# Attention with score products on 64-row halves of the array, two sets of query and key operands, tokens turned a batch ahead, and two queues for the operands

## The diff under test

The operands of a head now stand in one half of the array's rows only: row 63 of a half holds the maximum, and a product reads 64 rows (63 for the maxima). A product for the maxima of one head is issued next to a product for the exponentials of a head of the other half, and their masks likewise; a mask is now two products of 64 rows. `qx` is half as large, and `kx` and `qx` exist twice, for even and odd batches, as does `extended_qk`. Projections are ordered query, key, query, key, so that the loads of the first half can start after two of them. Keys are loaded through SyncE's queue and queries through GpSimd's. The pieces of a head's maxima are taken longest first. Tokens are turned in the output part of the batch two ahead. The routed outputs of batches 1 to 3 are loaded and summed inside the attention instead of before it. The loop over batches is written out. Some semaphores of DMAs are shared by the two feed-forward layers, and the 16-bit mask and identity are written by GpSimd's DMAs instead of ScalarE.

```diff
-PEAK_ROW = P - 1
+PEAK_ROW = P // 2 - 1
...
-        mask_b = keep("mask_b", [P, 2, P], BF16)
-        ident_b = keep("ident_b", [P, P], BF16)
+        mask_b = keep("mask_b", [P, 2, 2, P], BF16)
+        ident_b = keep("ident_b", [P, 2, P], BF16)
...
+def mix_tokens(dve, nc, tokens, both, weights, mixed_upto, mix_done, tokens_done):
+
+    for i in range(TT):
+        nc.vector.scalar_tensor_tensor(tokens[:, i, :], both[:, i, 0:D], weights[:, 0, i:i + 1], tokens[:, i, :],
+                                       ALU.mult, ALU.add).then_inc(mix_done, 1)
+    for i in range(TT):
+        dve.wait_ge(mix_done, mixed_upto + i + 1)
+        last = nc.vector.scalar_tensor_tensor(tokens[:, i, :], both[:, i, D:2 * D], weights[:, 1, i:i + 1],
+                                              tokens[:, i, :], ALU.mult, ALU.add)
+    last.then_inc(tokens_done, 1)
...
-                for c in range(NCH):
+                for c in range(1 if first else NCH):
...
-        kx = [sb(f"kx{u}", [P, UH, S], F32R) for u in range(2)]
-        qx = [sb(f"qx{u}", [P, 2 * UH, S], F32R) for u in range(2)]
+        kx = [[sb(f"kx{v}{u}", [P, UH, S], F32R) for u in range(2)] for v in range(2)]
+        qx = [[sb(f"qx{v}{u}", [P, UH, S], F32R) for u in range(2)] for v in range(2)]
...
-        extended_qk = nc.dram_tensor("extended_qk", (4, P, 3, S), F32).ap()
...
+        extended_qk = nc.dram_tensor("extended_qk", (2, 4, P, 3, S), F32).ap()
...
+        def bank_tokens(b, k):
+
+            return psum[:, {0: (BANK_M, BANK_M + 1), 1: (BANK_LATE, BANK_CTX)}.get(b, (BANK_CT[0], BANK_OUT[0]))[k], :]
...
+        def landing_of(c):
+
+            at = {1: 0, 2: 4 * off[TT], 3: 8 * off[TT] - 2 * TT * D}[c]
+            return probs[:, :, :].rearrange("p s c -> p (s c)")[:, at:at + 2 * TT * D].rearrange("p (a b) -> p a b", b=2 * D)
...
-            with eng.Fori(0, B - 2) as b:
+        ORDER = (0, 2, 1, 3)
+
+        def extend(eng, w, b, u, t):
+
+            feats = slice(UH * HD * u, UH * HD * (u + 1))
+            rows = slice((P // 2) * t, (P // 2) * t + ALIBI_ROW)
+            dst, n = ((kx[b % 2][u][rows], 2 + t), (qx[b % 2][u][rows], t))[w]
+            eng.dma_start(dst.bitcast(F32), extended_qk[b % 2, n, feats].rearrange("(h d) g c -> (d g) h c", d=HD))\
+                .then_inc(extended[w][u], 16)
+
+        def bodies(body):
+
+            for b in range(B):
+                body(b, min(B - 1 - b, 2))
 
...
+                for c in range(1, NCH):
+                    sp.dma_start(landing_of(c), mixed[c * 2 * S:(c + 1) * 2 * S, :]
+                                 .rearrange("(i p w) d -> p i (w d)", p=P, w=2)).then_inc(landed[c - 1], 16)
...
+                def store_and_extend(b):
+                    if b >= 2:
+                        sp.wait_ge(late_scores, (b - 1) * H)
                     for t in range(2):
-                        rows = slice((P // 2) * t, (P // 2) * t + ALIBI_ROW)
-                        for dst, n in ((kx[u][rows], 2 + t), (qx[u][rows, t * UH:(t + 1) * UH], t)):
-                            sp.dma_start(dst.bitcast(F32), extended_qk[n, feats].rearrange("(h d) g c -> (d g) h c", d=HD))\
-                                .then_inc(extended[u], 16)
-
-                store(0)
-                sp.wait_ge(split_stored, STORED)
-                for u in range(2):
-                    sp.wait_ge(aug_loaded[u], 5 * 16)
-                    extend(u)
+                        for p in (2 * t, 2 * t + 1):
+                            store(b, p)
+                        sp.wait_ge(split_stored, (b * 4 + 2 * t + 2) * STORED)
+                        if b < 2 and t == 0:
+                            sp.wait_ge(aug_loaded[b][0], 6 * 16)
+                        extend(sp, 0, b, 0, t)
+
...
-                        store(b + 1)
-                        sp.wait_ge(split_stored, (b + 2) * STORED)
-                        sp.wait_ge(late_scores, b * H + U2)
-                        extend(0)
-                        sp.wait_ge(late_scores, b * H + H)
-                        extend(1)
...
+                        store_and_extend(b + 1)
+                        sp.wait_ge(peak_placed, (b * 2 + 2) * PLACED)
+                        extend_second(b + 1)
...
+                def extend_queries(b):
+                    if b >= 2:
+                        pool.wait_ge(late_scores, (b - 1) * H)
...
+                    for t in (1, 0):
+                        extend(pool, 1, b, 1, t)
...
+                        extend_queries(b + 1)
+                        pool.wait_ge(peak_placed, (b * 2 + 2) * PLACED)
+                        extend_second_queries(b + 1)
...
+                        peak_row = slice((P // 2) * t + PEAK_ROW, (P // 2) * t + PEAK_ROW + 1)
+                        act.dma_start(qx[(n - 1) // 2 % 2][u][peak_row, :, :].bitcast(F32).rearrange("p h (i c) -> p (h i) c", c=P),
+                                      neg_peak[t * UH * TT:(t + 1) * UH * TT, :].bitcast(F32)).then_inc(peak_placed, 16)
...
+                    rows = slice((P // 2) * t, (P // 2) * t + PEAK_ROW)
+                    keys = max(256, (i + 1) * P)
+                    pe.matmul(psum[:, bank, col:col + keys], qx[q // 2 % 2][u][rows, j, i * P:(i + 1) * P],
+                              kx[q // 2 % 2][u][rows, j, 0:keys],
+                              start=col == 0, stop=False, skip_group_check=True)
...
+                def add_masks(*places):
+
+                    last = {}
+                    for h in range(2):
+                        for t, out, which in places:
+                            last[t] = pe.matmul(out, ident_b[half_of(t), h, :], mask_b[half_of(t), h, which, :], start=False,
+                                                stop=h == 1, skip_group_check=True)
+                    return last
...
+                def first_maxima(k, n):
+
+                    banks = [wait_ring(0, 0, 2 * len(PIECES) * (k // 2) + 2 * n + t) for t in range(2)]
+                    for i, col in PIECES[n]:
+                        for t in range(2):
+                            max_score(0, 0, k + t, banks[t], i, col)
+                    for i, col in PIECES[n]:
+                        last = add_masks(*[max_diagonal(k + t, banks[t], i, col) for t in range(2)])
+                    for t in range(2):
+                        last[t].then_inc(piece_done, 1)
+
...
+                def late_and_early(b, s):
+
+                    wait_early(b, s + 1)
+                    wait_late(b, s)
+                    for n in range(2):
+                        exp_score(b, s + 1, n)
+                        exp_score(b, s, 2 + n)
+                    for n in range(2):
+                        last = add_masks(exp_diagonal(s + 1, n), exp_diagonal(s, 2 + n))
+                    last[s % 2].then_inc(late_scores, 1)
+                    last[(s + 1) % 2].then_inc(early_scores, 1)
...
+                def both_early(b, s, u, q, k):
+
+                    for n in range(2):
+                        i = TT - 1 - n
+                        bank = wait_ring(u, q, len(PIECES) * k + n)
+                        if n == 0:
+                            wait_early(b, s)
+                        max_score(u, q, k, bank, i, 0)
+                        exp_score(b, s, n)
+                        last = add_masks(max_diagonal(k, bank, i, 0), exp_diagonal(s, n))
+                        last[k % 2].then_inc(piece_done, 1)
+                    last[s % 2].then_inc(early_scores, 1)
+
+                def both_late(b, s, u, q, k):
+
+                    n = 2
+                    bank = wait_ring(u, q, len(PIECES) * k + n)
+                    wait_late(b, s)
+                    for m, (i, col) in enumerate(PIECES[n]):
+                        max_score(u, q, k, bank, i, col)
+                        exp_score(b, s, 2 + m)
+                    for m, (i, col) in enumerate(PIECES[n]):
+                        last = add_masks(max_diagonal(k, bank, i, col), exp_diagonal(s, 2 + m))
+                    last[k % 2].then_inc(piece_done, 1)
+                    last[s % 2].then_inc(late_scores, 1)
 
                 def contexts(b, g):
 
...
-                        max_scores(1, b * 2 + 1, k, ALL[:-1])
+                            both_early(b, k + 1, 1, b * 2 + 1, k)
...
-                        if ahead and k < KD + 4:
-                            preparation(b + 1, k, turn_tokens, project)
...
+                            both_late(b, k + 1, 1, b * 2 + 1, k)
+                        else:
+                            max_scores(1, b * 2 + 1, k, 2)
+                        if ahead and k < 4:
+                            project(b + 1, k)
...
+                            late_and_early(b, U2 + k)
+                            if k == 5:
+                                contexts(b, 2)
...
+                        if ahead == 2 and i == TT - 1:
+                            for k in range(KD):
+                                turn_tokens(b + 2, k)
...
```

(60 more changed lines are left out.)

338 lines of the change are left out of this document (189 added, 149 removed).

## What the kernel has to compute

```python
def attention(x, Wqkv, b_qkv, Wout, b_out):      # 16 heads of 16
    qkv = x @ Wqkv.T + b_qkv
    q, k, v = jnp.split(qkv, 3, axis=-1)         # each to (B, S, H, hd)
    scores = jnp.einsum('bqhd,bkhd->bhqk', q, k) * scale
    scores = scores + alibi_bias(H, S)[None, :, None, :]
    scores = jnp.where(causal, scores, -1e9)
    p = jax.nn.softmax(scores, axis=-1)
    return jnp.einsum('bhqk,bkhd->bqhd', p, v).reshape(B, S, D) @ Wout.T + b_out

x = x + 0.5 * ffn(layernorm(x))      # 2 shared experts and the best 2 of 8, combined by weight
x = x + attention(layernorm(x))
x = x + 0.5 * ffn(layernorm(x))
```

## Baseline

| | |
|---|---|
| median of 3 runs | 773.02 us (771.66 to 774.13) |
| profiled execution | 771.69 us, span 769.9 us |
| mean granted TensorE clock | 0.897 |
| TensorE busy | 606.9 us (79%) |
| VectorE busy | 409.7 us (53%) |
| ScalarE busy | 291.8 us (38%) |
| first operation of the attention | at 225.4 us |
| first maximum scores | at 256.5 us |
| first exponential scores, last ones | at 274.0 us, at 533.8 us |
| TensorE busy from 230 to 550 us | 261 us of 320 |

### Profiler output for the unedited kernel

How to read it: one execution, slowest core, us unless ns; L and a number is a source line. 1 busy time by engine, 2 the same in 40 slices (tenths; PEclk the granted TensorE clock), 3 DMA queues, 4 the chain that set the end, 5 groups by cost and what they waited for, 6 DMA issues and landing times. The chain is left out here.

```text
span 769.9 us, 12412 instructions
## 1 busy us (share of the span) xinstructions
PE 606.9 (79%) x4106; PEld 486.0 (63%) x4106; DVE 409.7 (53%) x1016; ACT 291.8 (38%) x691; POOL 273.2 (35%) x253
## 2 busy tenths in 40 slices
PE   3899689999224678799789979898489985999960
PEld 3688478899113455566466737664378875999950
DVE  6638534544376657455654536470582592444426
ACT  3362236555101044335342435256145331555530
POOL 4373777777127100100100000000046448777740
PEclk9999979999658789899989998999769996999985
DMA  8430233533527716151705270500043201333328
GB/s 240 152 88 20 64 96 104 170 105 104 211 69 227 123 38 184 29 83 53 181 11 83 83 165 1 84 1 2 27 121 103 57 10 56 103 103 104 103 81 315
DMA packets 50597, 76.18 MB, mean 99 GB/s; under 512 B 6528, under 2 KB 28896, under 8 KB 50528
## 3 DMA queue, kind: packets, MB, share of 16 engines
q1 hardware_dynamic: 42352, 54.74, 26.9%
q0 software_dynamic: 7808, 20.61, 8.7%
q10 hardware_dynamic: 384, 0.13, 0.1%
HBM read 46.23 MB, written 29.10 MB: 98 GB/s over the span
## 5 line engine op out<-in xcount | busy, mean ns | idle before, releaser
L1531 DVE TENSOR_REDUCE peak<-psum 128x1 f32<-128x128 f32 (+3 forms) x256 | 112.2, 485 | 87.0 <-PE psum L1349 82.6
L1346 PE MATMUL psum<-kx,qx 127*128 127x256 f32 (+2 forms) x256 | 89.7, 410 | 15.8 <-DMA qx<-extended_qk 14.7
L1268 ACT ACTIVATE probs<-psum 128x896 f32<-128x896 f32 x64 | 58.7, 917 | 54.8 <-PE psum L1373 54.7
L1370 PE MATMUL psum<-qx,kx 128*128 128x512 f32 (+1 forms) x128 | 45.0, 435 | 24.1 <-DMA qx<-neg_peak 20.6
L449 POOL TENSOR_TENSOR b_wglo<-raw,b_wghi 128x704 fp32r<-128x704 f32 x1 | 1.7, 1684 | 173.8 <-ACT b_wghi L517 173.8
L1346 PEld LDWEIGHTS psum<-kx,qx 127*128 127x128 f32 x256 | 47.0, 205 | 18.8 <-issue 14.9
L1231 POOL TENSOR_TENSOR x<-x,bo 128x1024 f32<-128x1024 f32 (+1 forms) x4 | 9.4, 2340 | 131.6 <-DVE xt L166 131.6
L117 PE MATMUL psum<-b_eguhi,b_xnlo 128*128 x156 | 49.2, 357 | 3.1 <-issue 1.6
L117 PE MATMUL psum<-a_eguhi,a_xnlo 128*128 x156 | 49.0, 356 | 3.2 <-issue 1.8
L1349 PE MATMUL psum<-mask_b,ident_b 128*128 128x128 bf16 x256 | 49.7, 236 | 0.0
L1399 PE MATMUL psum<-probs,vx 128*32 128x128 f32 (+3 forms) x512 | 38.3, 449 | 1.7 <-DVE peak L1531 1.7
(11 more groups left out here) (352 smaller groups left out, 1860.6 us busy)
## 6 DMA issues: line engine op xcount, KB each, us to landing
extended_qk<-qkhi SPq DMA_DIRECT2D x32, 256.0 KB, 2.3
kx<-extended_qk SPq DMA_DIRECT2D x16, 384.0 KB, 8.7
qx<-extended_qk SPq DMA_DIRECT2D x16, 384.0 KB, 10.3
extended_qk<-qklo SPq DMA_DIRECT2D x16, 256.0 KB, 2.0
raw<-in_wg SPq DMA_DIRECT2D x16, 176.0 KB, 2.5
raw<-in_wu SPq DMA_DIRECT2D x16, 176.0 KB, 2.6
raw<-in_wd SPq DMA_DIRECT2D x16, 176.0 KB
x<-in_x SPq DMA_DIRECT2D x4, 512.0 KB, 6.6
```

Of the source, the lines that this page charges most:

```text
L1268: nc.scalar.activation(pr[:, off[0]:off[2]], psum[:, BANK_EARLY[s % 2]:BANK_EARLY[s % 2] + 2, :] .rearrange("p a c -> p (a c)")[:, 0:off[2 ...
L1346: pe.matmul(psum[:, bank, col:col + keys], qx[u][0:PEAK_ROW, t * UH + j, i * P:(i + 1) * P], kx[u][0:PEAK_ROW, j, 0:keys], start=col == 0, ...
L1370: pe.matmul(psum[:, bank + i, 0:S - i * P], keys(i), queries(i), start=True, stop=False, skip_group_check=True)
L1531: last = nc.vector.reduce_max(peak[:, at:at + 1], psum[:, ring[m % len(ring)], col:col + (i + 1) * P], AX_X)
```

## Timing with the edit

Run time went down by 2.9%.

| | before | after |
|---|---|---|
| median | 772.34 us (771.17 to 774.13, 4 runs) | 752.28 us (746.44 to 762.59, 4 runs) |
| ratio, 95% interval | | 0.971 (0.967 to 0.975) |
| profiled execution, span | 771.69 us, 769.9 us | 750.14 us, 748.3 us |
| mean granted TensorE clock | 0.897 | 0.885 |

The forecast was 735 us, range 720 to 755, so the result lies near the upper end of the range. The changed kernel's runs lie further apart than those of before.

The account below looks back on a forecast made before the run. The prediction took TensorE as the limit of the score stages before the change and VectorE after it. Pairs 16, token turns 9, waits 10 and start 3 us sum to 38 us: 773 - 38 = 735 us, range 720 to 755.

Parts of the forecast that it names:

- That VectorE would set the pace: Stages that make both kinds of scores: VectorE bounds a head at 1.8 us, winning 0.3 us each, some 16 us.
- 10 us from pairs: Stage A's part of the some 16 us forecast over 56 heads from 64-row products side by side; 32 heads are there.
- 9 us from the token turns: Three stages that also make the next batch's projections lose two token turns with their copies, about 3 us each.
- The waits, 10 us: TensorE's 20.6 us wait for the DMA placing the maxima: earlier operand loads win 10 us, as stores still run before them.
- The start, 3 us net: Before the attention: it begins some 9 us sooner, but sum loads stand ahead of the stores; 3 us net won.
- The other side, that the pairs don't overlap: 64-row products serialise, doubled masks cost 31 us over 56 heads against 22 us won: about 782 us; chance of slower 0.06.

## Afterwards

### Why the direction was right and the size was twice too large

The main cause of the 20 us is a shorter wait between the two stages of a batch, with TensorE's clock behind it. A small DMA writes the row maxima into the operands, and the exponential scores of stage B (heads 8 to 15) wait for it. Before, it was issued together with a full set of operand loads, and TensorE waited 20.6 us for it in all, after the change 4.4 us; the stretches from the turn of the maxima to stage B lost 11.8 us. Behind these waits of up to 6.8 us the kernel before ran the first 6 to 7 us of each stage B at a granted clock of 0.50 to 0.64, the changed kernel at 1.00, an estimated 8 us more. The cause of the shorter wait is shown in part: with the loads put back to their old time these waits and stages took 8.8 us more and the kernel 760.1 us instead of 752.3. The rest, about 11 us by this estimate, goes to the second queue and the smaller transfers together, which were not separated.

The second cause is that two products of 64 rows, one for a head's maxima and one for another head's exponentials, run side by side. In the stages B that make both, with three banks for the maxima, a head went from 2.09 to 1.59 us; of the 16.8 us that these stages won, about 9 us are left for the pairs when the clock's estimated 8 are taken off. The layout depends on them: with everything kept and only the halves chosen so that both products share their rows, a head took 2.24 us and the kernel 796.5 us, 3% slower than before the change. The Trainium skill, "TensorEngine Tiling (Array Packing)", section "Key Properties", says that different tiles can load weights and multiply in parallel; the trace agrees, with starts 0.01 us apart.

That the time came out inside the stated range of 720 to 755 us is partly luck: the stages B won 10 us more than their share of the forecast, about what the clock gave them, which the forecast did not name, and so made up for half of what the stages A missed. Another 3.5 us lie in the second feed-forward, where the profile's clock happened to be higher.

Step by step:

- **That VectorE would set the pace at an estimated 1.8 us, with 0.3 us won per head and 16 us over 56 heads: wrong, and in two directions.** The prediction took the sum of VectorE's busy time for a floor and treated all stages alike. In stages B the gain was 0.5 us a head, since VectorE can do a head's maxima in 1.59 us when it never runs dry: with a third bank in the last stage A it was busy 9.95 of 10 us at that pace. The 1.75 us of the forecast was a group's busy time in the kernel before, where work comes in pieces and is not back to back. By the estimate above, about half of stage B's gain is the clock: behind a wait of 6.5 us, for one, the kernel before ran the first 6.7 us of the stage at a granted clock of 0.64, the changed kernel at 1.00 throughout.
- **In stages A the gain was all but nothing: this is the step that failed.** Forecast were 10 us from pairs and 9 us from the token turns; the four stages together grew by 2.0 us. They have two score banks for the maxima. A plain head went from 2.25 to 2.05 us only, a head with a projection from 3.83 to 3.66 us, because TensorE waits for a bank and then VectorE waits for scores. Given a third bank, the last stage A fell from 18.4 to 14.9 us, 1.59 us a head. With a projection of one pass a head fell from 3.66 to 2.75 us: TensorE's projection lay in the open, although TensorE was no longer full. The token turns were priced too high: a head with one took 2.71 us in the kernel before (352.54 to 355.25 us), a plain one 2.25, so the two are worth an estimated 1 us a stage and not 3. The Trainium skill says on the tiling page, under "Gotcha 1: PSUM Pressure", that row tiling increases the pressure on PSUM, as different row tiles write to different banks; this case agrees in that a head with two banks took 0.16 us longer than one with three before the change (2.25 and 2.09) and 0.46 us longer after it (2.05 and 1.59).
- The first stage A was even 3.9 us longer. It took in the 3.3 us sum for batch 3, foreseen, and began at the half clock, not foreseen:

```profile
274.00:283.00 9.00, 8.97 (x58) 6.71 (x58) 4.71 (x12) 4.64 (x10) 0.00 (x0) 0.82 0.01 2
```

```profile
268.00:277.20 9.20, 4.27 (x37) 2.58 (x33) 8.88 (x23) 1.55 (x2) 2.70 (x2) 0.50 0.04 10
277.20:286.00 8.80, 8.65 (x50) 6.24 (x50) 1.85 (x4) 3.48 (x7) 0.00 (x0) 0.53 0.01 2
```

  These are stretches of the trace before (first fence) and after (second), with the granted clock as the third number from the end: 0.82 in the first 9 us of the stage before the change, 0.53 after it, behind 9.2 us in which TensorE was busy for 4.3 us.
- **The waits, 10 us: right in size.** The stretches between the turn of the maxima and stage B lost 11.8 us. That the shorter wait would also leave stage B its clock, worth an estimated 8 us, was not in the sum.
- **The start, 3 us net: too hopeful.** The attention's first operation came 5 us earlier (225.4 to 220.3 us), but the loads of the sums stood ahead of the operand stores and gave it back: the first maxima came at 259.7 us instead of 256.5. In five variants with the same code up to there they came at 255.7 to 257.7 us, so the net is about zero. The 3 us go with the first feed-forward of the profiled run, which ran at a granted clock of 0.93 against 0.95 to 0.97 in the others and before. From the attention's first operation to the first maxima it took 31.1 us before and 39.4 us after the change; with two of those loads moved behind the operands it took 34.9 us, so they are behind 4.5 of these 8.3 us.
- **The last stage B was left out of the sum** and went from 16.0 to 20.6 us: a head takes 1.65 us at full clock instead of 1.33, and the clock fell to 0.50 in the middle of it. By these distances an estimated 2 of the 4.6 us are the step and most of the rest the clock. That the step is longer because a late and an early score now wait for both releases by ScalarE is argued: without pairs in that stage a head took 1.90 us at the half clock, with them 2.30 us, but that run spent most of the stage at the half clock and has no total to compare.
- **The other side, that the pairs don't overlap:** its mechanism was real, its price too high. With products and doubled masks in the same rows a head in stage B took 0.15 us more than before (2.24 against 2.09), not 0.56; but the stages A were 4 to 9 us longer than in the changed kernel, partly at a lower clock, so the kernel took 796.5 us, more than the 782 us given.

TensorE's clock gave back a part of what was won. By an estimate from the mean granted clock, (1 - 0.897) x 2 x 769.9 = 159 us of the span before and (1 - 0.885) x 2 x 748.3 = 172 us after were at the lower level of 1.2 GHz. With two thirds of the projection taken out, one stage A took 23.0 us at a clock of 0.93 and its twin 29.6 us at 0.55, and the kernel won nothing. Less work is not all of it: with both products of a pair in the same rows TensorE had more to do, and the first three stages A still ran at 0.67, 0.85 and 0.83. What sets the clock within a stage stays open. The Trainium skill, "TensorE: Matmul & The Clock Gate", section "What's actually happening", states that the throttled clock is the default and activity releases it; the rows agree in part, as the low clock at the start of the stages B stood behind waits of TensorE (6.5 us before 0.64), but in the twin stages of 23.0 and 29.6 us the instructions were the same.

### What to carry to other kernels

Before counting a faster producer as a gain down to the consumer's busy time, look at how many buffers lie between the two: here the same pair of engines ran at 2.05 us a head with two banks and at 1.59 us with three. When heads have few rows, put two of them in the two halves of the array and issue products of different halves next to each other; it pays even if small products double. Price each stage by itself, with its banks and what else TensorE does in it, and price a wait together with the clock of the stage behind it. Widen the range where TensorE is made less busy, since its clock may answer.

### What the runs showed of the hardware that was not expected

- Products that follow each other in the same 64 rows cost little for being many: 8 more mask products of 128 columns per head went with a head that was 0.15 us longer (2.09 to 2.24 us, both at full clock), an estimated 0.02 us each.
- VectorE took the 1,280 columns of a head's maxima in 1.59 us when fed without gaps, while the same operations add up to 1.94 us by their mean durations (4 x 485 ns): neighbours overlap.
- The granted clock of TensorE was 0.55 over a whole stage of 29.6 us in which TensorE was busy for 27.95 us by the record, with a third of the projection's products left in it; the same instructions one batch earlier had 0.93.
- The write of the maxima, two pieces of 8 KB, landed 1.8 us after its issue with no operand loads beside it, 3.6 to 6.0 us when such loads had started earlier, and 6.5 to 8.0 us when they started with it.
